# Scores as running sums over keys in PSUM, and a new first stage, in a one-core language-model block

### What does this kernel compute?

```python
h = relu(grouped_conv(embedding[x]))            # x: 2 x 1024 ids, 128 features
n = layernorm(h)
q, k, v = n @ Wq.T, n @ Wk.T, n @ Wv.T          # 8 heads of 64
attn = softmax(q @ k.T * 64 ** -0.5)            # float32, 1024 keys
h = h + (attn @ v) @ Wo.T + n
n = layernorm(h)
xa = layernorm(n) * ln_g + ln_b                 # "normed"
xa = xa @ attn_w.T + attn_b + n
y = gelu(xa @ fc1[e].T + b1[e]) @ fc2[e].T + b2[e]   # expert e by position, 8 experts
out = h + gelu(y @ next_w.T + next_b)
```

### What was edited?

The chunks of keys are taken in another order: even tiles 0, 2, 4, 6 of a half are key chunks 0 to 3 and stay in slot 0, odd ones are chunks 4 to 7 and stay in slot 1. Tiles 0 and 1 are computed as before, with the maximum's term. Every later tile adds onto the scores left in its slot the product of the queries with the difference between its key chunk and the one before, in three terms and without the maximum's. VectorE makes these differences, rounded and rest, when it splits the keys. The maxima go as single elements by transfer from their columns to rows, eight transfers for each half, in place of two transposes, a copy with change of sign and two transfers. Maxima and expert-layer items have slot 2, keys, queries and denominators one bank of the former output accumulator, and the output accumulates in the other bank. GpSimd adds even and odd tiles in two chains and joins them. In the first stage the ids come once (8 KB), are spread over the partitions by matmuls, and several operations are done by groups of four chunks. In the last step ScalarE makes the norms of the first batch, and the output projection of that batch is made in two items.

```diff
-AHEAD, ROWS_AT = 12, 9
-WARM_START, WARM_SPLIT = 24, 10
+AHEAD = 10
+ROW_COUNT = 16 * 2 * GROUP
+WARM_START = 7
...
+def chunk_of(kc):
+    return kc // 2 + kc % 2 * (KCH // 2)
...
+def place(item):
+    if item[0] == "exp":
+        return item[2] % 2
+    return SUMS_SLOT if item[0] in ("max", "nt", "xa", "last den") else SIDE
...
 def part_items(s, part):
     maxes = [("max", *m) for m in MAXES[AHEAD + 2 * (s * PARTS + part):][:2]]
-    items = maxes[:1]
-    items += [("exp", *u) for u in units_of(s, part)] + maxes[1:] + beside_values(s, part)
+    items = maxes[:1] + side_item(s, part)
+    items += [("exp", *u) for u in units_of(s, part)] + maxes[1:]
...
 # SyncE: the rows of the maxima
-                sp.wait_ge(rows_made, 2 * v + half + 1)
-                for h in range(2):
-                    sp.dma_start(neg_rows[v % 2][h * D:h * D + 1, half * BANK:(half + 1) * BANK].bitcast(F32)
-                                 .rearrange("a (c n) -> a c n", c=GROUP), neg_max[:, h, :].bitcast(F32)).then_inc(rows_loaded, 16)
+                for c in range(GROUP):
+                    qc = half * GROUP + c
+                    if i == 0:
+                        sp.wait_ge(max_joined, c + 1)
+                    for h in range(2):
+                        sp.dma_start(max_rows_of[v % 2][h * D:h * D + 1, qc * CHUNK:(qc + 1) * CHUNK].bitcast(F32),
+                                     maxes[:, h, qc:qc + 1].bitcast(F32)).then_inc(rows_loaded, 16)
...
 # TensorE: the scores
-                terms = ((k_round[p], q_round[p]), (k_round[p], q_rest[p]), (k_rest[p], q_round[p]), (one_rows, neg_rows[p]))
+                if kc < 2:
+                    whole, rest = slice(chunk_of(kc) * CHUNK, (chunk_of(kc) + 1) * CHUNK), slice(kc * CHUNK, (kc + 1) * CHUNK)
+                    terms = [(k_round[p], whole, q_round[p]), (k_round[p], whole, q_rest[p]), (k_rest[p], rest, q_round[p]),
+                             (minus_rows, slice(0, CHUNK), max_rows_of[p])]
+                else:
+                    at = (chunk_of(kc) - kc % 2 - 1) * CHUNK
+                    own = slice(at, at + CHUNK)
+                    terms = [(k_step_round[p], own, q_round[p]), (k_step_round[p], own, q_rest[p]), (k_step_rest[p], own, q_round[p])]
...
+                        last = pe.matmul(slot[:, h * BANK:(h + 1) * BANK], ks[head_rows(h), keys], qs[head_rows(h), cols],
+                                         start=(i == 0 and kc < 2), stop=(i == len(terms) - 1), skip_group_check=(kc > 1))
...
 # VectorE: the differences of keys, in two halves of a step
+            def key_steps(v, half, piece):
...
+                later, before = piece[:, CHUNK:BANK], k_before[:, :]
...
+                dve.tensor_tensor(k_step_round[p][:, own], later, before, ALU.subtract).then_inc(step_rounded, 1)
+                dve.wait_ge(step_rounded, count)
+                dve.tensor_tensor(later, later, k_step_round[p][:, own].bitcast(F32), ALU.subtract).then_inc(step_partly, 1)
+                dve.wait_ge(step_partly, count)
+                dve.tensor_tensor(k_step_rest[p][:, own], later, before, ALU.subtract).then_inc(step_split, 1)
+                dve.tensor_tensor(k_rest[p][:, first], piece[:, 0:CHUNK], k_round[p][:, half * BANK:half * BANK + CHUNK].bitcast(F32),
+                                  ALU.subtract).then_inc(split, 1)
...
 # ScalarE: ahead of each half of the rounded keys
+                            act.copy(k_before[:, :], piece[:, 0:BANK - CHUNK]).then_inc(k_copied, 1)
...
 # GpSimd: two chains
+                chain = odd_sum if kc % 2 else even
...
+                first = probs[kc - 2] if kc < 4 else chain
+                pool.tensor_tensor(chain[:, :, :], first[:, :, :], probs[kc][:, :, :], ALU.add).then_inc(own, 1)
...
+                pool.tensor_tensor(even[:, :, :], even[:, :, :], odd_sum[:, :, :], ALU.add).then_inc(own, 1)
...
 # first stage
-            for b in range(B):
-                sp.dma_start(ids[:, b * S:(b + 1) * S], x[b:b + 1, :].partition_broadcast(128)
-                             .rearrange("p a n -> p (a n)")).then_inc(ids_loaded, 16)
+            sp.dma_start(ids_rows.bitcast(I32), x.rearrange("b (g n) -> (b g) n", g=NG // B)).then_inc(ids_loaded, 16)
...
+            for g in range(NG):
+                pe.matmul(bank(IDS_BANK[g]), row_select[:, g:g + 1].broadcast_to([NG, 128]), ids_whole,
+                          start=True, stop=True).then_inc(ids_spread, 1)
```

More of the change, by code:

```diff
@@ L100, in part_items @@
         items += [("o", s, 0)] * (s + 1 < STEPS) + [("inv", s - 1)] * (s > 0)
-    if s == STEPS - 1 and part in (1, 2):
-        items.append(("norms", 2 - part))
+    if s == STEPS - 1 and part in (1, 2, 3):
+        items.append(("norms", part))
     return items
@@ L312, in release, with pieces_before, pieces_of, place_of @@
             return (inverted, STEPS + item[1]) if kind == "last den" else (den_copied, item[1] + 1)
+        def pieces_before(item):
+            return 4 * item[1] + 2 * (item[0] == "q") + sum(item[2:])
+        def pieces_of(item, slot):
+            return [(piece, slot[:, i * BANK:(i + 1) * BANK]) for i, piece in enumerate(item[2:] or (0, 1))]
+        def place_of(n):
+            return slots[PLACES[n]] if PLACES[n] < SLOTS else acc_o[:, BANK:2 * BANK]
+        def out_bank(s, half):
+            return acc_o[:, BANK:2 * BANK] if (s, half) == (STEPS - 1, 1) else acc_o[:, 0:BANK]
         def head_rows(h):
@@ L430, in values @@
                 last.then_inc(v_filled, 1)
-            pe.wait_ge(x_normed, KCH)
             for g in range(NG // B):
-                x_to_features(g)
+                pe.wait_ge(x_normed, GROUP * (g + 1))
+                x_to_features(g, bank(CONV_BANK[g])).then_inc(xt_filled, 1)
             def prep_item(item, slot):
-                kind, v = item[0], item[1]
-                p = v % 2
+                kind = item[0]
+                if kind != "features":
+                    v = item[1]
+                    p = v % 2
                 if kind in "qk":
                     w = "qk".index(kind)
-                    for half in range(2):
+                    for half, piece in pieces_of(item, slot):
+                        if v == 0 and kind == "k":
+                            pe.wait_ge(x_rest, half + 1)
                         cols = slice(v // PAIRS * S + half * BANK, v // PAIRS * S + (half + 1) * BANK)
                         for i, (ws, xs) in enumerate(((wR, xR), (wL, xR), (wR, xL))):
-                            last = pe.matmul(slot[:, half * BANK:(half + 1) * BANK], ws[:, w, v % PAIRS, :], xs[:, cols],
-                                             start=(i == 0), stop=(i == 2))
-                elif kind == "max":
+                            last = pe.matmul(piece, ws[:, w, v % PAIRS, :], xs[:, cols], start=(i == 0), stop=(i == 2))
+                elif kind == "features":
+                    pe.wait_ge(x_late_normed, 1)
+                    for g in range(NG // B, NG):
+                        last = x_to_features(g, slot[:, g % (NG // B) * BANK:(g % (NG // B) + 1) * BANK])
+                else:
                     _, _, qc, half = item
-                    if qc == 0 and half == 0:
-                        pe.wait_ge(rounded, 2 * v + 2)
+                    if qc % GROUP == 0 and half == 0:
+                        pe.wait_ge(rounded, 4 * v + 3 + qc // GROUP)
                     for h in range(2):
@@ L455, in prep_item, with wo_half @@
                                          k_round[p][head_rows(h), half * BANK:(half + 1) * BANK], start=True, stop=True)
[L456 to L461, removed]
                 last.then_inc(filled, 1)
-            def wo_half(b, half, slot):
+            def wo_half(b, half, to):
                 for j in range(half * GROUP, (half + 1) * GROUP):
+                    own = slice((j - half * GROUP) * C, (j - half * GROUP + 1) * C)
                     for r in range(PAIRS):
-                        last = pe.matmul(slot[:, j * C:(j + 1) * C], attn_out[:, b * PAIRS + r, j * CHUNK:(j + 1) * CHUNK],
+                        last = pe.matmul(to[:, own], attn_out[:, b * PAIRS + r, j * CHUNK:(j + 1) * CHUNK],
                                          woT[:, r, :], start=(r == 0), stop=(r == PAIRS - 1))
@@ L495, in ffn_item @@
                     pe.wait_ge(wo_loaded, 16)
-                    wo_half(0, 0, slot)
-                    last = wo_half(0, 1, slot)
+                    last = wo_half(0, item[1], slot)
                 elif kind == "nt":
@@ L610, in _ @@
                 prep_item(item, slots[n % SLOTS])
-                if item == LATE_FEATURES_BEHIND:
-                    pe.wait_ge(x_late_normed, 1)
-                    pe.wait_ge(v_sb, KCH)
-                    for g in range(NG // B, NG):
-                        x_to_features(g)
                 for t in VALUES_BEHIND.get(item, ()):
@@ L699, in _ @@
             relu(3)
-            x_round(0)
-            x_round(1)
+            for g in range(NG // B):
```

(71 more changed lines are left out.)

357 lines of the change are left out of this document (201 added, 156 removed).

### What does the profiler show before the change?

How to read it: one execution, slowest core, us unless ns; L and a number is a source line. 1 busy time by engine, 2 the same in 40 slices (tenths; PEclk the granted TensorE clock), 3 DMA queues, 4 the chain that set the end, 5 groups by cost and what they waited for, 6 DMA issues and landing times.

```text
span 433.5 us, 6555 instructions
## 1 busy us (share of the span) xinstructions
PE 415.9 (96%) x2658; PEld 249.1 (57%) x2658; DVE 255.5 (59%) x329; ACT 204.8 (47%) x285; POOL 295.3 (68%) x145
## 2 busy tenths in 40 slices
PE   8798999999999999999999999999999969999996
PEld 7775545454555445554545554455558435479895
DVE  1687675665657565756666574757562890365322
ACT  1455535454455445454554444545452624435663
POOL 3061278978798889889987998798888584710012
PEclk9999999999999999999999999999999989999999
DMA  6000000000200010001025000100070002000001
GB/s 232 2 1 2 0 2 0 3 0 2 51 2 0 3 49 2 0 3 49 2 72 174 2 0 3 49 3 0 3 242 2 0 3 50 2 0 14 14 24 50
DMA packets 7962, 12.03 MB, mean 28 GB/s; under 512 B 2684, under 2 KB 5244, under 8 KB 7932
## 3 DMA queue, kind: packets, MB, share of 16 engines
q1 hardware_dynamic: 7356, 10.63, 8.1%
q10 hardware_dynamic: 576, 0.98, 0.7%
HBM read 10.38 MB, written 1.11 MB: 26 GB/s over the span
## 4 chain that ended last, share of the span: by engine, by line
PE 91%; DVE 6%; ACT 2%; issue 1%; POOL 0%; ACTq 0%; POOLq 0%
PE acc_o L530 27%; PE slot L518 26%; PE slot L453 10%; PE slot L446 6%; PE slot L468 3%; PE acc_o L429 3%; PE acc_o L588 3%; PE slot L577 3%; DVE normed L951 2%; PE acc_o L390 2%; PE slot L541 2%; PE slot L460 1%; PE slot L405 1%; PE slot L484 1%; PE slot L486 1%
## 5 line engine op out<-in xcount | busy, mean ns | idle before, releaser
L1080 POOL TENSOR_TENSOR sums<-sums,probs 128x1024 f32<-128x1024 f32 x94 | 224.1, 2384 | 38.2 <-ACT probs L715 28.1
L882 DVE TENSOR_REDUCE half_maxes<-slot 128x2 f32<-128x1024 f32 x128 | 156.5, 1225 | 96.5 <-PE slot L453 96.1
L715 ACT ACTIVATE probs<-slot 128x1024 f32<-128x1024 f32 x128 | 124.8, 1024 | 131.6 <-PE slot L518 131.5
L530 PE MATMUL acc_o<-probs,v_all 128*64 128x512 f32 x512 | 124.1, 606 | 0.0
L530 PEld LDWEIGHTS acc_o<-probs,v_all 128*64 128x64 f32 x512 | 31.3, 136 | 60.5 <-issue 45.2
L1080 POOL TENSOR_TENSOR sums<-probs 128x1024 f32<-128x1024 f32 x16 | 38.2, 2386 | 30.6 <-ACT probs L715 30.6
L453 PE MATMUL slot<-k_round,q_round 64*128 64x512 f32 x256 | 57.7, 449 | 0.7 <-DVE half_maxes L882 0.7
L453 PEld LDWEIGHTS slot<-k_round,q_round 64*128 64x128 f32 x256 | 23.9, 183 | 53.2 <-issue 46.9
L518 PE MATMUL slot<-q_round,k_round 64*128 64x512 f32 x256 | 51.4, 398 | 1.2 <-DVE k_rest L877 1.0
L518 PE MATMUL slot<-q_rest,k_round 64*128 64x512 f32 x256 | 50.6, 390 | 0.0
L518 PE MATMUL slot<-q_round,k_rest 64*128 64x512 f32 x256 | 50.5, 390 | 0.0
(11 more groups left out here) (116 smaller groups left out, 413.2 us busy)
## 6 DMA issues: line engine op xcount, KB each, us to landing
inv_sb<-inv_scratch SPq DMA_DIRECT2D x14, 256.0 KB, 3.9
v_all<-in_fc SPq DMA_DIRECT2D x4, 512.0 KB, 4.9
fc_late<-in_fc SPq DMA_DIRECT2D x4, 512.0 KB, 6.4
residual<-in_x SPq DMA_DIRECT2D x2, 512.0 KB, 5.7
out_h<-probs SPq DMA_DIRECT2D x8, 128.0 KB, 1.8
v_all<-in_w ACTq DMA_DIRECT2D x3, 256.0 KB, 7.2
neg_rows<-neg_max SPq DMA_DIRECT2D x32, 2.0 KB
woT<-in_wo SPq DMA_DIRECT2D x1, 256.0 KB, 7.5
```

The costliest lines, as they stand in the source:

```text
L530: last = pe.matmul(acc_o[head_rows(h), cols], v_all[:, s, kc, head_rows(h)], probs[unit(s, kc, half) % TILES][:, h, :], start=(kc == 0), s ...
L715: act.activation(probs[u % TILES][:, :, :].rearrange("p h n -> p (h n)"), slot[:, :], ACT.Exp, scale=SCALE).then_inc(exped, 1)
L882: dve.reduce_max(half_maxes[:, :, qc, keys], slot[:, :].rearrange("p (h n) -> p h n", h=2), AX.X).then_inc(maxed, 1)
L1080: pool.tensor_tensor(sums[s % 2][half][:, :, :], before[:, :, :], probs[kc][:, :, :], ALU.add).then_inc(summed[s % 2][half], 1)
```

### What were the times without the change?

| what | value |
|---|---|
| median of 3 runs | 436.65 us (435.57 to 439.5) |
| the profiled execution | 435.45 us, span 433.5 us |
| TensorE matmul busy | 415.9 us (96%) |
| GpSimd busy | 295.3 us (68%) |
| VectorE busy | 255.5 us (59%) |
| ScalarE busy | 204.8 us (47%) |
| TensorE busy from 90 to 135 us | 45.00 of 45 us |
| GpSimd busy there | 38.47 us |
| VectorE busy there | 27.86 us |
| addition of two tiles on GpSimd (128x1024) | 2,384 ns, 110 of them |
| mean granted clock | 0.996 |

### What was predicted before the run?

The prediction took TensorE to bound the kernel in the attention steps. From 437 us it took a gross gain of 39 us and added 21 us of costs, giving 419 us, range 402 to 435.

### Did it help?

Faster: a run takes 3.1% less time than it did.

The changed kernel takes 423.06 us (median of 4 runs, 421.36 to 424.52) against 436.11 us on the same chip: a ratio of 0.9687, 95% interval 0.9619 to 0.9754. The profiled execution spans 420.6 us, before it spanned 433.5 us.

A forecast was written before the change was run, and what follows sets the result against it.

The forecast's parts named there:

- the fourth term of matmuls: Attention steps, TensorE: 96 of 128 score tiles lose the maximum's row, 0.23 us each, a gain of 22 us.
- The waits for the maxima's slot: Attention: all maxima share one slot, so some 32 parts wait 0.2 us each, a cost of 6 us.
- The keys' differences: Four VectorE passes ahead of the second reduction, two parts of seven steps: some 0.8 us each, a cost of 11 us.
- The start: First stage: ids spread by TensorE, smaller groups and ten maxima ahead instead of twelve were to gain 8 us.
- The transposes: Attention: 16 pairs that made the maxima's rows, holding TensorE 0.31 us each, go: a gain of 5 us.
- The wait of 4.2 us: The sums' matmul's single wait behind neg_max goes, through own banks per kind of item and norms off VectorE: 4.2 us.
- The row transfers: Eight per half in single 4-byte elements; issue and landing may exceed the six microseconds available: 4 us allowed over all.
- The way to the other side: Row transfers take some 9 us, 16 halves wait 3 us each, GpSimd falls behind: 450 us; slower by over 1% 0.09.

The follow-up runs named there:

- ten warm-up calls: The kernel after with 10 instead of 7 double matmuls on the identity at the very start of TensorE (WARM_START): 424.5 us, 0.9753 of the kernel before.

### Why the time came out as it did, point by point

The kernel became 13 us faster (436.1 to 423.1 us; 12.9 us in the profiled spans), and the forecast was 419 us, with 402 to 435 as its range. Direction and size came out; of the terms of the sum, some were missed, in both directions. "Attention" is here the time from the first tile of scores to the first matmul of the experts, a "plain" part one that holds scores and values alone.

**The main cause.** The gain comes from the fourth term of matmuls, which 96 of 128 score tiles lost. With it put back in them the attention took 11.7 us longer (336.45 in place of 324.79 us), and a step 40.73 us in place of 39.21. But its matmuls were 22.1 us of a full TensorE (0.23 us from start to start). Part of the difference is a wait that the shorter tiles laid bare: between two tiles of raw scores that use one slot, VectorE must reduce the first, which ends 1.77 us after that tile's first matmul, and TensorE, where nothing holds it, comes to the second after 1.72 us. With reductions that read half of the scores, and TensorE's work unchanged, the kernel took 411.2 us, 11.9 us less, and a plain part 3.90 us in place of 4.12. The kernel before with the same terms left out, and nothing else, gained 9.1 us in attention, about as much as the whole change. All the rest of the change together brought nothing there: 334.06 us before, 336.45 us with the new structure and four terms in every tile; 324.99 and 324.79 us with three terms in 96 of them.

**The waits for the maxima's slot** were put at 6 us, 0.2 us in each of 32 parts, and a plain part is 0.22 us longer than with the short reductions. Right, though the tiles between fill 1.72 us and not the 1.6 of the forecast; half of the 0.22 us is that the next matmuls start 0.43 us behind a tile that came late, not 0.32. Together with the waits behind the keys' passes, forecast as 17 us in all, they were 12.6 us by the short reductions.

**The keys' differences** (four passes of VectorE in place of one, for each half of the keys) were put at 11 us, 0.8 us in each of two parts of seven steps. With one pass in place of four a step lost 0.71 us (39.21 to 38.50) and the attention 6.2 us, about half of the forecast: only the second of the two parts is delayed (5.64 to 5.04 us), and the first, whose tiles have four terms, hardly (5.63 to 5.53).

**The start** is the step that failed: 8 us were expected, and 2.1 us came. The new first stage did bring the keys' first product forward by 5.1 us in the profiled execution (22.02 to 16.96 us). But from there to the first reduction it took 8.89 us, before the change 5.73. The four passes are made twice ahead of that reduction, and the sum had counted them in the steps but not here, where VectorE is in the chain. With one pass for each half it took 5.23 us, 3.7 us less. The change also left out ten warm-up calls (matmuls on the identity) that filled TensorE's gap at this place, where the granted clock was 1.00 before; now TensorE came back behind the gap at 0.51. With sixteen such calls in the gap the clock stayed at 1.00, and the stretch to the first tile of scores was 1.4 us shorter. With the keys in one pass the clock stayed at 1.00 as well, and from the keys' product to the first tile of scores it took 23.4 us, not 28.4. The 2.1 us themselves are not firm: of two profiles of the same program up to there, one had the first tile of scores at 45.35 us and one at 49.78, and before the change it was at 47.45.

**Left out of the sum** was that keys and queries are made in four pieces of one bank, not in two of two banks. Beside a plain part of 4.36 us a whole one cost 1.62 and 1.66 us (parts of 5.98 and 6.02), 3.3 us a step. A piece costs 1.10 us (5.46 against 4.36, both with four terms), of which its products are 0.69 us and the rest lies in the seams before and behind it, 4.4 us a step. Over seven steps the difference is some 8 us. This rests on rows and the lengths of parts; no run undid the split.

**The transposes** cost more than their 0.31 us each: the parts that held them were 0.38 us longer than plain ones (4.74 against 4.36), 6 us in all and not 5. **The wait of 4.2 us** went as forecast, but in the same step TensorE now waits 2.3 us for a reduction, and from 341 to 345 us, behind it, the granted clock was 0.69. **The row transfers** were allowed 4 us; TensorE stood idle 1.1 us for them, and the two parts where they show are 1.3 us longer than their like.

**The way to the other side** was that the row transfers of a half would take 9 us and GpSimd fall behind. From the first issue of a half's eight transfers to the last landing it was 6.4 to 7.5 us (13.1 in the first, whose maxima come one by one), and from 90 to 300 us GpSimd was busy 185.71 us against 185.88 before, 34.7 us of a step of 39.2, and waited 23.9 us for exponentials. Neither bound. The 450 us did not add up either: sixteen waits of 3 us in place of the 4 us allowed make some 463.

The attention's books: 22.1 + 6.0 + 4.2 us gone, 12.6 us of waits for reductions and 7.8 us for pieces come, which leaves 11.9; 9.3 us were measured. The last step's new wait and the row transfers are of the size of the rest, but no run took them apart. That the total came within 4 us of the forecast is in part luck: the start brought 6 us less and the pieces cost 8 us that the sum did not have, while the waits for reductions cost 4 us less and the transfers some 3 us less than forecast.

### What carries over to other kernels?

Before counting what a saved matmul is worth, look at what it was hiding: find two uses of one buffer with that matmul between them, and compare the time until the reader is done (here 1.77 us) with the work that is left until the second use (here 1.72 us). Beyond that point the next thing to shorten is the reader or the distance between the two uses, and an experiment that halves the reader with all else unchanged prices it in one run. Work that is free beside a full TensorE is not free in a prologue, where it stands in a chain (here 3.7 us), and there it can also cost the clock behind it (here 1.4 us).

### What did the runs show of the hardware that was not expected?

The same instructions at the start ran at two rates: the convolution's 32 matmuls of 128 columns took 3.84 us in five profiles (before, before with 96 tiles of three terms, after, short reductions, ten warm-up calls) and 5.88 to 5.97 us in three (four terms, keys in one pass, sixteen calls later on). Three microseconds in their midst hold 29 matmuls in the kernel after and 16 in the one with sixteen calls, while the granted clock of the stretch reads 1.00 in both: at the start the clock's record does not tell the rate. The slow rate began before them, in the products that spread the ids (the convolution starts at 7.50 and 8.58 us), and all in all the keys' first product moved from 16.96 to 20.09 us. The kernel before, with 24 warm-up calls, had no late start in its profile, and 13 of its runs spread over 2.0 us, but four others over 4.5 us. The Trainium skill states on its page TensorE: Matmul & The Clock Gate (section Part 1: The HAM clock gate) that how many matmuls run at the lower rate at the start varies between runs of one kernel. The trace agrees in that it varied between profiles whose program is the same up to there; it cost 3.1 us at a time.

128 transfers of 128 single 4-byte elements each (20,960 of 25,857 packets are under 512 bytes) did little harm beside full compute: 0.6 us to issue, 2.0 us to land (medians), 3.1 at most, and 1.3 us of longer parts in all.

Where TensorE goes on to another kind of item, the next group started 0.32 to 0.33 us after the matmul before it even where nothing was late (217.59 to 217.92, 211.90 to 212.22), and 0.43 us behind a tile that had waited (219.41 to 219.84), against 0.23 us in pitch. Between two tiles of scores, where a semaphore is waited for too, it stayed 0.23 us (218.39 to 218.62), so a wait alone does not bring it; what does is not shown. An item split in two has one more such seam, of 0.1 us or more.
